# Second attention: three of sixteen pairs of row maxima taken by way of key differences

**Profiler page.** One profiled execution on the slowest core, in us unless ns is written; L12 is line 12 of the kernel. 1 busy time (PEld: TensorE's weight loads), 2 busy tenths in 40 slices (PEclk: granted clock), 3 DMA queues, 4 the chain that ended last, 5 costly groups with the idle time before them and its releaser, 6 DMA issues. The chain is left out here.

```text
span 2053.3 us, 32652 instructions
## 1 busy us (share of the span) xinstructions
PE 1796.1 (87%) x12065; PEld 646.5 (31%) x12065; DVE 1482.7 (72%) x3109; ACT 1106.1 (54%) x1385; POOL 645.5 (31%) x776
## 2 busy tenths in 40 slices
PE   6547899999999999999789988888888888889798
PEld 3115333333333333333333341211211211112465
DVE  5875766666666766665354589999999999995643
ACT  4402245454444444445333238888887888887432
POOL 0031544554454454442141402402501320001154
PEclk9768999999999999999989989999999999999898
DMA  4000000000000000000130201221211221211114
GB/s 132 0 0 1 1 12 25 24 30 23 23 23 23 23 23 23 23 23 34 27 115 11 103 1 37 79 80 50 78 64 59 79 74 58 76 59 35 62 31 144
DMA packets 56266, 91.62 MB, mean 45 GB/s; under 512 B 21652, under 2 KB 30164, under 8 KB 55980
## 3 DMA queue, kind: packets, MB, share of 16 engines
q1 hardware_dynamic: 54540, 85.86, 12.1%
q0 software_dynamic: 1280, 2.62, 0.5%
q10 hardware_dynamic: 288, 1.05, 0.2%
HBM read 46.15 MB, written 38.51 MB: 41 GB/s over the span
## 5 line engine op out<-in xcount | busy, mean ns | idle before, releaser
L1760 DVE TENSOR_REDUCE h_m_half<-h_ps_max 128x1 f32<-128x512 f32 x1024 | 635.8, 682 | 32.1 <-PE h_ps_max L1367 29.4
L1616 ACT ACTIVATE h_P<-h_ps_st 128x1024 f32<-128x1024 f32 x512 | 497.8, 1023 | 86.0 <-PE h_ps_st L1383 83.4
L998 ACT ACTIVATE l_P<-l_ps_st 128x1024 f32<-128x1024 f32 (+3 forms) x384 | 306.9, 809 | 288.3 <-PE l_ps_st L846 287.3
L846 PE MATMUL l_ps_st<-l_Q,l_K 64*128 64x512 f32 (+3 forms) x1536 | 327.8, 506 | 2.5 <-DMA l_Q<-l_m_row 2.5
L1087 DVE CUSTOM_DVE_ANT_0 l_masked<-l_ps_t,l_mask 128x384 bf16<-128x384 f32 (+3 forms) x512 | 230.2, 487 | 82.3 <-PE l_ps_t L804 80.8
L1393 PE MATMUL h_ps_o<-h_P,h_V 128*9 128x512 f32 x2048 | 267.7, 595 | 0.7 <-ACT h_P L1616 0.5
L1367 PE MATMUL h_ps_max<-h_K,h_Q 48*128 48x512 bf16 x1024 | 201.0, 389 | 66.9 <-DVE h_m_half L1760 64.8
L1090 DVE TENSOR_REDUCE l_m_half<-l_ps_t 128x1 f32<-128x512 f32 x256 | 164.8, 686 | 95.3 <-PE l_ps_t L804 95.1
L1047 POOL TENSOR_SCALAR_AFFINE_SELECT l_P<-l_P 128x256 f32<-128x256 f32 x256 | 103.3, 409 | 375.5 <-ACT l_P L998 375.0
L1383 PE MATMUL h_ps_st<-h_Q,h_K 51*128 51x512 bf16 x1024 | 167.3, 379 | 14.4 <-ACT h_P L1616 10.3
L1367 PEld LDWEIGHTS h_ps_max<-h_K,h_Q 48*128 48x128 bf16 x1024 | 49.2, 93 | 387.2 <-DVE h_m_half L1760 372.8
(11 more groups left out here) (452 smaller groups left out, 2235.9 us busy)
## 6 DMA issues: line engine op xcount, KB each, us to landing
sums<-l_o SPq DMA_DIRECT2D x15, 512.0 KB, 2.6
sums<-h_o SPq DMA_DIRECT2D x15, 512.0 KB, 2.6
h_K<-k_parts SPq DMA_DIRECT2D x32, 192.0 KB
h_Q<-q_parts SPq DMA_DIRECT2D x32, 192.0 KB
y_rows<-zero SPq DMA_DIRECT2D x8, 512.0 KB, 4.9
c_W<-c_W SPq DMA_DIRECT2D x32, 128.0 KB, 2.1
c_W<-in_W SPq DMA_DIRECT2D x16, 256.0 KB, 4.0
c_back<-y_rows SPq DMA_DIRECT2D x16, 256.0 KB, 5.4
```

What stands on the lines that cost most here:

```text
L846: last = pe.matmul(ps_st[x % 2][:, a, 0:w], K[n // NG % 2][rows, kt * 128:(kt + 1) * 128], Q[n % NQ][rows, c, p, q0 - c * CH:q0 - c * CH + ...
L998: act.activation(P[e % PR][:, :, 0:w], ps_st[slot["s", n, i, p] % 2][:, :, 0:w], ACT.Exp, scale=0.125).then_inc(consumed, 1)
L1616: act.activation(P[e % PR][:, :, :], ps_st[x % 2][:, :, :], ACT.Exp, scale=1.0 / 12.0).then_inc(consumed, 1)
L1760: dve.tensor_reduce(m_half[:, half, 2 * p + a, qt:qt + 1], ps_max[:, t % NB, :], AX.X, ALU.max, negate=True)\
```

**Starting point.**

| | value |
|---|---|
| time, median of 3 | 2065.22 us (2065.14 to 2065.44) |
| span of the profiled execution | 2053.3 us |
| PE busy | 1796.1 us |
| DVE busy | 1482.7 us |
| ACT busy | 1106.1 us |
| POOL busy | 645.5 us |

**Computes.**

```python
query = qt_c + qt_r                      # qt_r, kt_r: turned by position
key = kt_c + kt_r
value = heads(ct_kv @ Wu_v_w + Wu_v_b)
attn = jnp.einsum('bhqd,bhkd->bhqk', query, key) / scale
attn = jax.nn.softmax(attn, axis=-1)
out = jnp.einsum('bhqk,bhkd->bhqd', attn, value)
```

**Change tried.** For a query tile and pair of heads in `DIFFERENCES`, in groups 1 to 15, a maximum over keys k and k + 512 is written as max(a, b) = a + max(b - a, 0). GpSimd forms the differences of the keys once for each sequence and splits them into three bf16 parts; they are stored, and loaded for each group (`Kd`). TensorE multiplies the queries by them into a slot of `ps_st`, ScalarE stores the positive part of the two heads into one of two buffers `above`, and VectorE adds the products with the first 512 keys and takes the minimum of the negated sums in one operation per head. The unit of the second 512 keys falls away, and its place in `m_half` is set to a constant once. The places of the units in TensorE's order are worked out anew (`plan`): all of them are spread over the steps, and the steps that had fewer units (`SKIP`) are gone.

```diff
@@ -1191,17 +1191,46 @@
     NI, NPAIR = 2 * KT, KT * HG
     HALF = NPAIR // 2
     LEAD, TURNS, INVERT_AT = 8, (6, 14), 8
-    NB, PR, NBUF, NOB, NLOAD, MIX = 3, 4, 4, 4, 4, 16
+    NB, PR, NBUF, NOB, NLOAD, MIX, DMIX = 3, 4, 4, 4, 4, S.heads.MIX, S.heads.DMIX
+    DIFFERENCES = {5: (2, 0), 7: (3, 0), 13: (6, 0)}
     PROJECT = [(x, c) for x in ("ka", "ct", "x", "y") for c in range(2)]
-    AT, SKIP = {}, set()
+    AT = {}
     for b in range(1, B):
         for k, (x, c) in enumerate(PROJECT):
             AT[(b - 1) * NG + k // 4, (1, 3, 9, 11)[k % 4]] = (x, b, c)
-            SKIP.add(((b - 1) * NG + k // 4, (5, 7, 13, 15)[k % 4]))
     for b in range(B - 1):
-        SKIP |= {((b + 1) * NG + g, i) for g in (2, 3) for i in (5,)}
         AT[(b + 1) * NG + 2, 2] = ("out", b, 0)
         AT[(b + 1) * NG + 3, 2] = ("out", b, 1)
+    for n in range(NGR - 1):
+        for i, (qt, p) in DIFFERENCES.items():
+            AT[n, i] = ("d", n + 1, 4 * qt + 2 * p)
+
+
+    pairs, plan = [], {}
+    for n in range(NGR):
+        pairs += [(n, u) for u in range(NPAIR) if not (n and (u // 4, u // 2 % 2) in DIFFERENCES.values() and u % 2)]
+    number = {x: k for k, x in enumerate(pairs)}
+    behind = {("d", n, u): number[n, u] for n, u in pairs if ("d", n, u) in AT.values()}
+    before = {}
+    for k, key in enumerate(key for _, key in sorted(AT.items()) if key[0] == "d"):
+        before[key] = k
+    settled = {(n, c): number[n, NPAIR // 2 * (c + 1) - 1 if (n, NPAIR // 2 * (c + 1) - 1) in number else NPAIR // 2 * (c + 1) - 2] + 1
+               for n in range(NGR) for c in range(2)}
+    given = HALF + LEAD
+    for n in range(NGR):
+        until = number.get((n + 1, 0), len(pairs)) + (HALF + LEAD - len(DIFFERENCES) + 1 if n + 1 < NGR else 0)
+        steps = range(NI) if n + 1 < NGR else range(4)
+        places = []
+        for i in steps:
+            places.append((n, i, "first" if (n, i - 1) in AT else "second"))
+            places.append((n, i, "third"))
+            if (n, i) in AT:
+                places.append((n, i, "fourth"))
+        first = given
+        for k, place in enumerate(places):
+            upto = first + -(-(until - first) * (k + 1) // len(places))
+            plan[place] = range(given, upto)
+            given = upto
 
 
     NORM = [(x, b) for x in ("center", "rows", "spread") for b in (2, 3)]
...
@@ -1237,6 +1266,8 @@
         xc, sq, rows = o[NOB - 2:], inv, [sb(f"rows{b}", [D, 128]) for b in range(2)]
         flat = [sb(f"flat{i}", [128, HG * T // 128]) for i in range(2)]
         moved = sb("moved", [D, T])
+        G.Kd = [sb(f"Kd{i}", [128, 2, CH], BF16) for i in range(2)]
+        above = [S.zero[:, :].rearrange("p (a c) -> p a c", a=2), sb("above", [128, 2, CH])[:, :, :]]
         m_half = sb("m_half", [128, 2, HG, KT])
         m_neg = [sb(f"m_neg{c}", [128, HG, KT // 2]) for c in range(2)]
         m_rest = [sb(f"m_rest{c}", [128, HG, KT // 2]) for c in range(2)]
...
@@ -1337,7 +1372,15 @@
                 to = free_slot(item[key])[:, :, :].rearrange("p a c -> p (a c)")
                 if kind == "ka" and b >= 2:
                     pe.wait_ge(shifted, b - 1)
-                if kind == "ct":
+                if kind == "d":
+                    n, qt, p = b, c // 4, c // 2 % 2
+                    pe.wait_ge(loads[n % NBUF], 16 * NLOAD * (n // NBUF + 1))
+                    pe.wait_ge(G.kd_loads[n % 2], 32 * ((n + 1) // 2))
+                    for a in range(2):
+                        rows = slice(64 * a, 64 * a + D6)
+                        last = pe.matmul(to[:, a * CH:(a + 1) * CH], Q[n % NBUF][rows, p, qt * 128:(qt + 1) * 128], G.Kd[n % 2][rows, p, :],
+                                         start=True, stop=True)
+                elif kind == "ct":
                     last = pe.matmul(to[:, 0:CH], Wd[:, :, :].rearrange("d x i -> d (x i)"), S.hT[:, batch(b, c)], start=True, stop=True)
                 elif kind == "ka":
                     last = pe.matmul(to[:, 0:CH], Wk[:, :], S.hT[:, batch(b, c)], start=True, stop=True)
...
@@ -1472,36 +1516,30 @@
             idle_products(12)
             turn(0)
             for u in range(HALF, HALF + LEAD):
-                maxima(0, u)
+                maxima(u)
                 idle_products(2)
-            pairs = iter(range(HALF + LEAD, NGR * NPAIR))
-
-            def next_maxima():
-                v = next(pairs, None)
-                if v is not None:
-                    maxima(v // NPAIR, v % NPAIR)
+
+            def next_maxima(n, i, place):
+                for k in plan.get((n, i, place), ()):
+                    maxima(k)
 
             for n in range(NGR):
                 for i in range(NI):
                     if i in TURNS and 2 * n + 1 + TURNS.index(i) < 2 * NGR:
                         turn(2 * n + 1 + TURNS.index(i))
                     key = AT.get((n, i))
-                    follows = (n, i - 1) in AT
                     scores(n, i, 0)
-                    if follows:
-                        next_maxima()
+                    next_maxima(n, i, "first")
                     scores(n, i, 1)
-                    if not follows and (n, i) not in SKIP:
-                        next_maxima()
+                    next_maxima(n, i, "second")
                     if n + i:
                         values(n if i else n - 1, (i - 1) % NI)
-                    next_maxima()
+                    next_maxima(n, i, "third")
                     if key and key[0] == "out":
                         output(key)
-                        next_maxima()
                     elif key:
                         product(key)
-                        next_maxima()
+                    next_maxima(n, i, "fourth")
                     if n == NGR - 1 and i == KT + 1:
                         spread_last_sums(0)
                     if n == NGR - 1 and i == NI - 3:
...
@@ -1554,7 +1592,13 @@
                 act.wait_ge(st_ready, sum(k[0] != "turn" for k in order[:x]) + 1)
                 if b >= 2 and kind in ("ka", "x", "y"):
                     act.wait_ge(mixed, MIX * (b - 1))
-                if kind == "ct":
+                if kind == "d":
+                    if before[key] == 0:
+                        act.wait_ge(S.rows_cleared, 16 * S.rows_count)
+                    elif before[key] >= 2:
+                        act.wait_ge(reduced, 2 * [behind[x] for x in before if before[x] == before[key] - 2][0] + 2)
+                    act.activation(above[before[key] % 2].rearrange("p a c -> p (a c)"), ps, ACT.Relu).then_inc(consumed, 1)
+                elif kind == "ct":
                     act.activation(ct[:, cols], ps[:, 0:CH], ACT.Identity, bias=bd[:, 0:1]).then_inc(consumed, 1)
                 elif kind == "ka":
                     act.activation(a_[1][:, cols], ps[:, 0:CH], ACT.Identity, bias=S.vec("Wk_r_b")).then_inc(consumed, 1)
...
@@ -1749,20 +1794,32 @@
                 dve.scalar_tensor_tensor(out=S.hT[:, batch(b)], in0=S.hT[:, batch(b)], scalar=S.mod[:, 1, 4, b:b + 1],
                                          in1=ps, op0=ALU.mult, op1=ALU.mult).then_inc(ln_scaled, 1)
 
-            for n in range(NGR):
-                for u in range(NPAIR):
-                    qt, p, half = u // 4, (u // 2) % 2, u % 2
-                    if n >= 2 and u == INVERT_AT:
-                        invert(n - 2)
-                    for a in range(2):
-                        t = 2 * (n * NPAIR + u) + a
-                        dve.wait_ge(max_ready, t + 1)
-                        dve.tensor_reduce(m_half[:, half, 2 * p + a, qt:qt + 1], ps_max[:, t % NB, :], AX.X, ALU.max, negate=True)\
-                           .then_inc(reduced, 1)
-                    if n == 0 and u - 3 in NORM_AT:
-                        normalise(*NORM_AT[u - 3])
-                    if u % HALF == HALF - 1:
-                        settle(n, u // HALF)
+            for k, (n, u) in enumerate(pairs):
+                qt, p, half = u // 4, (u // 2) % 2, u % 2
+                if n >= 2 and u == INVERT_AT:
+                    invert(n - 2)
+                d = item.get(("d", n, u))
+                for a in range(2):
+                    t, to = 2 * k + a, m_half[:, half, 2 * p + a, qt:qt + 1]
+                    if d is not None and a == 0:
+                        dve.wait_ge(consumed, d + 1)
+                    dve.wait_ge(max_ready, t + 1)
+                    if d is None:
+                        dve.tensor_reduce(to, ps_max[:, t % NB, :], AX.X, ALU.max, negate=True).then_inc(reduced, 1)
+                    else:
+                        over = above[before["d", n, u] % 2][:, a, :]
+                        dve.tensor_tensor_reduce(out=over, in0=ps_max[:, t % NB, :], in1=over, scale=-1.0, scalar=-NEG,
+                                                 op0=ALU.add, op1=ALU.min, accum_out=to).then_inc(reduced, 1)
+                if n == 0 and u - 3 in NORM_AT:
+                    normalise(*NORM_AT[u - 3])
+                for c in range(2):
```

(87 more changed lines are left out.)

**Estimate beforehand.** Second attention: VectorE bounds groups without projections, the ScalarE-TensorE chain through two score slots those with. 18 us gained in nine groups less 6 us lost in six gives 12 us gained, 2053 us, range 2032 to 2070.

**Outcome.** The edit cost 0.78% of the run time.

The kernel became slower: 2081.13 us (median of 4, 2080.58 to 2082.72) against 2065.33 us (median of 4, 2065.14 to 2069.11), ratio 1.0078, 95% interval [1.0064, 1.0092]. That is 15.8 us more where 12 us less was forecast.

The account below looks back on a forecast made before the run.

Parts of the forecast that it names:

- Cost of the operations: Second attention, 45 pairs: VectorE saves 1.02 us a pair, 46 us in all; ScalarE's added passes cost 0.97 us each, 44 us.
- VectorE's share falls to 37.2 us and ScalarE's rises to 35.9 us: Groups without projections, about 40.3 us each: ScalarE comes close behind VectorE; 2 us gained in each of nine, 18 us.
- The even placing: Six groups with projections: more even places of the maxima and less waiting behind VectorE give back about 2 us.
- One us lost in each group with projections: Six groups where ScalarE is the limit: 2.9 us added, about 2 us given back, 6 us lost in all.
- The strongest way to the other side: Passes cost 2.9 us in six projection groups, 17 us; others gain only 0.5 us each: 2078 us. Slower: chance 0.21.
- The POOL and DMA work added between batches has slack: Between batches: the added POOL and DMA work was said to have slack; no time was counted for it.

**Why the prediction was wrong.**

The main cause of the measured outcome: the three engines are tied together step by step, as TensorE works in the fixed order of its queue into two score slots and three banks of maxima. So work spared on VectorE bought little, most of it lost again to uneven placing, while passes added to ScalarE lengthened the path. Two ways of taking the change apart show it. In the first, the new placing and the spared maxima alone, without difference products and passes, took 2073.3 us against 2065.4: slower, with some 44 us less for VectorE and nothing more for ScalarE. Passes and their products then cost the other 7.8 us (in the attention of the profiled executions the two parts are 2.7 and 12.8 us). With the pass cut to 8 columns, and products and slots kept, the kernel took 7.0 us more than before, so by the times what they cost is ScalarE's time. In the second, passes and products added to the kernel before, with nothing spared, cost 36.6 us (2104.2 us; 37.0 in the attention), and sparing and placing anew gave back some 21. Either way the sum is the measured 15.8 us. The parts depend on the order in which they are taken, which is itself a sign that the engines' times don't simply add. That it is the number of slots and banks which ties them is read from the timelines; no run had more of either.

Point by point:

- Cost of the operations: right. A sum-and-minimum was put at 0.65 us and its readout at 0.08; they took 57.7/90 = 0.64 and 0.08 us. 46 us were to be spared on VectorE, 42 were. A pass was put at 0.97 us and took 1.02.
- "VectorE's share falls to 37.2 us and ScalarE's rises to 35.9 us", and so 2 us gained in each of nine groups without projections, 18 us: this is the step that failed. It took the length of a group for the larger of the engines' sums. Plain groups grew by 0.5 us, those with an output product by 1.6 us, 9.8 us lost in the nine. Without any passes a second half with an output product had VectorE busy for 16.5 us and ScalarE for 16.0 and still took 19.0, against 20.1 before, when VectorE was busy for all of it. In the kernel before ScalarE idles 0.53 us in a plain step, between two handovers. A pass added there, queued behind a unit of maxima, doesn't fill that gap but comes after it: it began after 0.55 us of idling, held the next scores back for 0.95 us and, through them, VectorE for 0.87 us. So VectorE being full 43.93 of 44 us did not make ScalarE's 18% of idle time free.
- The even placing, counted as a gain in the groups with projections, was a loss. With units left out it puts three into some steps and one beside them; such a pair of steps took 5.67 us against 4.94 for two plain steps with as many units, and with three banks the burst of six maxima was not carried over to the step that is short of them: in the step of three TensorE waited 0.57 and 0.25 us for VectorE to free a bank, and in the step of one VectorE idled 0.69 us for a product. In the groups with an output product the first half kept all its 16 units, in such bursts, and grew from 20.5 to 22.6 us, 22.3 of it without any passes. With the passes gone, letting the steps of the differences hold two units at most brought 11.6 us (2073.3 to 2061.7 us); with the passes it brought nothing (2081.7 us), as the bursts moved to the projection steps. With all 32 units kept and only the placing and the GpSimd and DMA work of the change, the kernel took 2071.6 us, 6.2 more than before.
- One us lost in each group with projections: near in size, by luck. They grew by about 1.3 us, but 0.9 of it was there without any passes, from the placing or the side work. The passes, put at 2.9 us of which 2 would be given back, added about 0.4.
- The strongest way to the other side, 2078 us, came within 3 us of the time, by another road and so in part by luck: it had the groups without projections gain 0.5 us each, and they lost; it had those with projections lose 2.9 us each, and they lost 1.3.
- "The POOL and DMA work added between batches has slack", put at nothing: not so for the DMA queue. The maxima reach `h_Q` by DMA two steps after they are turned. TensorE's wait for that transfer was 1.7 us in all before and 6.4 us after; with no passes and at most two units in the steps of the differences it reached 15.1 us, and that kernel, with only the gain of the change left in, ended at 2061.7 us, 3.7 us under before. The DMA records of its longest wait show what stood ahead. The four transfers of the maxima, 48 packets of 256 bytes, were issued from 1472.9 us and moved from 1478.6 to 1479.5, right behind the change's own load of key differences, 96 packets of 2048 bytes that moved from 1475.2 to 1479.2. In the kernel before they were issued from 1472.1 us and moved from 1473.5 to 1475.9. No run leaves these loads out, so what they cost by themselves isn't measured.

The order of TensorE's queue matters here, as the trace of the kernel with the passes added shows: the unit of maxima at 1772.87 us needed nothing of ScalarE, yet followed scores that waited 0.95 us for it. Whether more room would have spared VectorE its 0.87 us was not shown: the kernel has two score slots, three banks of maxima and one accumulator of values, and no run here had more of them.

**What to carry to other kernels.**

Before moving work from a full engine to one with slack, look in the timeline of one step at where the slack lies: if it is a wait between two handovers, new work queued behind the same handover may add most of its length (in this loop with two slots 0.82 us for a pass of 1.02 us, its product included). With buffers as few as here, add up the longest path of each step, not each engine's total over the stage, and expect that what one step has too much of is lost for the next (here 5.67 us for a step of three units and one of one, against 4.94 us for two of two). When a change adds a transfer to a queue that later steps wait on, look at what then stands ahead of theirs (here 96 packets that moved for 4.0 us, and behind them maxima for which TensorE waited 3.5 us). Measure the two halves of such a trade apart, the sparing without the cost first: here it alone said that 3.7 us at most were to be won with the placings tried.

**What the runs showed that was not expected.**

- Taking 46 us of passes, with their products, out of the changed kernel gave 7.8 us (12.8 in the attention of the profiled executions), adding them to the kernel before cost 36.6 us. In halves with steps of three units of maxima they cost next to nothing (22.3 us a half without them, 22.6 with them).
- A pass of 8 columns still took 178 ns, one of 1024 columns 1024 ns: the time did not fall in proportion to the columns.
- GpSimd's and the DMA queue's added work moved the first store of sums by no more than 4.3 us and without a pattern (1245.9 to 1247.8 us in the six experiments, 1245.75 before, 1250.09 after).
